# TensorE packs a graph's adjacency from the upper halves of the loaded f32 words, and ScalarE's pass over them only counts

## The chip, the cores and the metric

One NeuronCore of a Trainium2 chip runs the whole program. The metric is device time in microseconds (us) of one execution, median over several runs. The core has TensorE (PE, with its weight loads as PEld), VectorE (DVE), ScalarE (ACT), GpSimd (POOL) and the queue engine SyncE (SP), which here only issues transfers.

## The reference

Two graph layers over 4096 nodes with 256 features. The adjacency is a 4096x4096 f32 matrix of zeros and ones in which about one entry in a thousand is one (some four per row).

```python
h = relu(layernorm(x))
# layer 0: attention over the neighbours
node_att = softmax(h @ node_w, axis=0)
hw = h @ edge_w
e = where(adj > 0, hw @ hw.T, NEG_BIG)
out = adj * (node_att * softmax(e, axis=1)) @ (h @ weight)
x = x + out + bias
# layer 1: hyperbolic midpoint over the same neighbours
h = relu(layernorm(x))
XW = mobius_matvec(W1, h)
gamma = 2 / (1 - sum(XW * XW))
nom, denom = adj @ (gamma * XW), adj @ (gamma - 1)
alpha = adj.sum(axis=1)          # a count of ones: this is what ScalarE counts
x = x + expmap0(relu(logmap0(mobius_scalar_mul(alpha, midpoint(nom, denom)))))
```

## The kernel before

The kernel works on lists of edges instead of the dense matrix. The 32 blocks of 128 rows are taken in 8 groups of 4 (`GB`). Each block of the adjacency, 128x4096 f32 or 2 MB, is loaded once and is handled in two units of 2048 columns (`UNITS`), so a group has units 0 to 7, and units 2b and 2b+1 belong to its block b.

**The packing.** `unit_conv` (L614) is ScalarE's pass over a unit: it copies 128x2048 f32 to bf16 (`abf`, one buffer for each half of a block) and sums the row in the same instruction (`cnt`). `unit_pack` (L751) is TensorE's: 8 matmuls of 128x256 bf16 (L760), each with a diagonal of another power of two, add 16 column blocks into one PSUM tile, so that a row's neighbours stand there as a few large keys. A block's first matmul (L756) adds the column number and waits for the PSUM tile (`key`). `keys` on VectorE (L916 to L925) takes the sixteen largest keys of a row for two blocks at a time, and `edge_list` (from L951 on) turns them into edge numbers.

**The loads.** The adjacency lies in two SBUF buffers, `adu[:, 0]` and `adu[:, 1]`, for even and odd blocks. `load_block` (L598) is issued by SyncE; for block n it waits until ScalarE has passed over both units of block n-2. That is all that frees the buffer, since TensorE reads `abf`. `unit_conv` waits for the load, and for TensorE's packing of two units before, which frees `abf`. `unit_pack` waits for the conv of its unit.

**The first stage**, up to about 97 us, goes over the groups of x: load, layernorm, transposes (L233), products (L251), a split of the result in three bf16 parts. Beside it, group 0 of the adjacency is packed, one unit a step. SyncE's queue is written by hand there: for each group a store of h (L1646), the load of x two groups on (L1632), and after each odd group a block of the adjacency (L604). The queue is in order, so what stands behind a waiting entry waits with it.

**The second stage**, to about 440 us, is a pipeline in which every step handles four groups at once: it packs group n, makes the edge list of n-1 into one-hot matrices (L1018, L1021), takes the attention of n-2 (products L870 on TensorE, dots L1053 on VectorE, the neighbours' rows gathered by GpSimd's indirect transfers, L715), and aggregates n-3 (L821, L792). Groups 1 to 7 are packed in steps 1 to 7; the middle steps are a rolled loop. TensorE's order in a step is: transposes and aggregation, units 0 and 1, ten or so products L870, units 2 and 3, more products, units 4 and 5, more products, units 6 and 7, then sums by slot (L894) and the rest of the aggregation (L821). ScalarE does units 2 to 7 of the group in the middle of the step, and units 0 and 1 of the **next** group near its end.

**The last stage** is the second layer: products (L1565), a table, 160 gathers (L1387) and the aggregation L1438. It reads no adjacency.

Of the kernel before, what the change touches and what calls it, by code (L numbers as in the profile page):

```python
# [24 lines left out]
ACT = mybir.ActivationFunctionType  # L25
F32 = mybir.dt.float32
BF16 = mybir.dt.bfloat16
# [12 lines left out]
GB = 4  # L40
# [5 lines left out]
def gnn_program(nc, x, adj, weight, bias, node_w, edge_w, W1, out):  # L46
# [11 lines left out]
    KEY = 256  # L58
    BITS = N // KEY
    UNITS = 2  # L60
    UW = N // UNITS
# [12 lines left out]
    with ExitStack() as ctx:  # L74
# [38 lines left out]
        def arena(off, *shape, dt=F32):  # L113
            n = 1
            for s in shape:
                n *= s
            words = n if dt == F32 else (n + 1) // 2
            v = work[:, off:off + words]
            if dt != F32:
                v = v.bitcast(dt)  # L120
            if len(shape) == 2:
                v = v.rearrange("p (a b) -> p a b", a=shape[0])
            if len(shape) == 3:
                v = v.rearrange("p (a b c) -> p a b c", a=shape[0], b=shape[1])
            return v, off + words
# [198 lines left out]
        ew, o = arena(P0_AT, KD, D)  # L324
        ewT, o = arena(o, KD, D)
        res, o = arena(o, 2, GB, D)
        nw, o = arena(o, KD)
# [21 lines left out]
        hn, o = arena(0, NB, D)  # L349
        hnT, o = arena(o, KD, N)  # L350
        em, o = arena(o, N)
        ad, o = arena(o, N)
        pt, o = arena(o, 2, CH)
        stg, o = arena(o, D)
        gT, o = arena(o, KD, P)
        xr, o = arena(o, D)
        ag, o = arena(o, D)
        agT, o = arena(o, KD, P)
        sc, o = arena(o, 8)
# [99 lines left out]
        def ga_act(a):  # L459
# [21 lines left out]


        adu, o = arena(0, 2, UNITS, UW)
        abf, o = arena(o, UNITS, UW, dt=BF16)
        gat, o = arena(o, 2 * GT, D)
        gat = gat.rearrange("p (k n) d -> p k n d", k=2)
        wid, o = arena(o, BITS, P, dt=BF16)
        idb, o = arena(o, P, dt=BF16)
        iokb, o = arena(o, KEY, dt=BF16)
        upper, o = arena(o, P, dt=BF16)  # L490
        iow, o = arena(o, EW, dt=F16)
        iok, o = arena(o, KEY)
        posc, o = arena(o, TILES)
        t16, o = arena(o, 2, GB, SLOTS)
        ia, o = arena(o, GB, SLOTS)
        ib, o = arena(o, GB, SLOTS)
        wf, o = arena(o, GB, SLOTS)
        cf, o = arena(o, GB, SLOTS)
        tp, o = arena(o, GB, SLOTS)
        r1, o = arena(o, GB, SLOTS)  # L500
        e48, o = arena(o, GB, BPW * SLOTS)
        s16, o = arena(o, GB, SLOTS)
        nv, o = arena(o, 2, GB)
        nvb, o = arena(o, GB, dt=BF16)
        cnt, o = arena(o, 2, GB, UNITS)
        ends, o = arena(o, 2, GB)
        vt, o = arena(o, GB, 2 * SLOTS + 2, dt=F16)
        oh, o = arena(o, 2 * GT, SLOTS)
        oh = oh.rearrange("p (k n) s -> p k n s", k=2)
        rr, o = arena(o, GT)  # L510
        jt, o = arena(o, GT, SLOTS)
        jj, o = arena(o, GT)
        ixf, o = arena(o, 2, GT)
        ee, o = arena(o, 2, GT)
        es, o = arena(o, GB, SLOTS)
        sm, o = arena(o, 6, GB)
        pr, o = arena(o, GB, SLOTS)
        e3, o = arena(o, GT, 4, dt=BF16)
        m3, o = arena(o, GB, 4, dt=BF16)
        pe_, o = arena(o, GT)  # L520
        ot, o = arena(o, GT, P, dt=BF16)
        otp, o = arena(o, GT, P)
        am1, o = arena(o, GB, EW, dt=BF16)
# [22 lines left out]
        L = {n: sem("fa_" + n) for n in (  # L546
            "conv",
            "pack",
            "key",
            "nv",  # L550
            "start",
            "m",
            "v",
            "idx",
# [43 lines left out]
        def load_block(e, n, k):  # L598
            if isinstance(n, int) and n < 2:
                rows_n = adj[n * P:(n + 1) * P, :]  # L600
            else:
                e.wait_ge(L["conv"], UNITS * (n - 1))
                rows_n = adj[bass.ds(n * P, P), :]
            e.dma_start(adu[:, k, :, :].rearrange("p h n -> p (h n)"), rows_n).then_inc(L["adj"][k], 16)  # L604

# [7 lines left out]
        def unit_conv(a, g, k, u):  # L613
            b, h = u // UNITS, u % UNITS  # L614
            a.wait_ge(L["adj"][b % 2], 16 * (2 * g + b // 2 + 1))
            a.wait_ge(L["pack"], UNITS * GB * g + UNITS * b + h + 1)
            a.activation(abf[:, h, :], adu[:, b % 2, h, :], ACT.Copy,  # L617
                         accum_out=cnt[:, k, b, h:h + 1]).then_inc(L["conv"], 1)

        def early_act(a):  # L620
# [130 lines left out]
        def unit_pack(t, g, u, banks):  # L751
            b, h = u // UNITS, u % UNITS
            into = bank[banks[b % 2]]
            if h == 0:
                t.wait_ge(L["key"], GB * g + b + 1)
                t.matmul(into[:, 0:KEY], idb, iokb, start=True, stop=False)  # L756
            t.wait_ge(L["conv"], UNITS * GB * g + UNITS * b + h + 1)
            for m in range(BITS // UNITS):
                mm = h * BITS // UNITS + m
                last = t.matmul(into[:, 0:KEY], wid[:, mm, :], abf[:, h, m * KEY:(m + 1) * KEY],  # L760
                                start=False, stop=(mm == BITS - 1))
            last.then_inc(L["pack"], 1)

# [181 lines left out]
        def edge_list(d, g, k, at_):  # L945


                ti, tw = ia.bitcast(I32), ib.bitcast(I32)
                if at_:
                    d.wait_ge(L["es"], at_[0] + 1)  # L950
                    d.scalar_tensor_tensor(es, pr, -1e30, es_sums, ALU.mult, ALU.add)  # L951
                then(d, d.tensor_copy(ti, t16[:, k, :, :]))
                if at_:
                    d.tensor_reduce(sm[:, 0, :], es, AX, ALU.max)
                then(d, d.tensor_scalar(ti, ti, KEY - 1, None, ALU.bitwise_and))
                if at_:
                    d.tensor_scalar(sm[:, 1, :], sm[:, 0, :], -1.0, None, ALU.mult)
                    d.tensor_copy(m3[:, :, 0], sm[:, 0, :])
                d.tensor_copy(cf, ti)
                if at_:  # L960
                    d.drain().then_inc(L["smax"], 1)
                    d.tensor_tensor(sm[:, 4, :], sm[:, 0, :], m3[:, :, 0], ALU.subtract)
                else:
                    d.drain()
                then(d, d.tensor_tensor(wf, t16[:, k, :, :], cf, ALU.subtract))
                if at_:
                    d.tensor_copy(m3[:, :, 1], sm[:, 4, :])
                then(d, d.tensor_scalar(tp.bitcast(I32), wf.bitcast(I32), MASK, None, ALU.bitwise_and))
                if at_:
                    d.tensor_tensor(m3[:, :, 2], sm[:, 4, :], m3[:, :, 1], ALU.subtract)  # L970
                    d.drain().then_inc(L["m3"], 1)
                for v in range(BPW):
                    if v + 1 < BPW:
                        d.tensor_tensor(r1, (wf, r1)[v > 0], tp, ALU.subtract)
                    then(d, d.tensor_tensor(e48[:, :, v * SLOTS:(v + 1) * SLOTS], tp, cf, ALU.add))
                    if v + 1 < BPW:
                        then(d, d.tensor_scalar(tp.bitcast(I32), r1.bitcast(I32), MASK, None, ALU.bitwise_and))
                for b in range(GB):
                    d.max(s16[:, b, 0:8], e48[:, b, :])
                d.drain()  # L980
                for b in range(GB):
                    d.match_replace(e48[:, b, :], s16[:, b, 0:8], e48[:, b, :], -1.0)
                d.drain()
                for b in range(GB):
                    d.max(s16[:, b, 8:16], e48[:, b, :])
                d.drain()
                d.tensor_scalar(wf, s16, float(KEY), None, ALU.is_ge)
                d.tensor_scalar(tw, s16.bitcast(I32), 23, None, ALU.logical_shift_right)
                d.tensor_reduce(alpha[:, grp(g)], cnt[:, k, :, :], AX, ALU.add)
                then(d, d.tensor_copy(ti, s16))  # L990
                d.tensor_reduce(nv[:, k, :], wf, AX, ALU.add)
                then(d, d.tensor_scalar(ti, ti, KEY - 1, None, ALU.bitwise_and))
                d.tensor_copy(nvb, nv[:, k, :])
                d.drain().then_inc(L["nv"], 1)

                d.tensor_tensor(sm[:, 5, :], alpha[:, grp(g)], nv[:, k, :], ALU.not_equal)
                d.tensor_scalar(vt[:, :, 0:SLOTS], tw, EXP, None, ALU.subtract)
                d.tensor_copy(vt[:, :, SLOTS:2 * SLOTS], ti)
                d.drain()
# [840 lines left out]
```

## Time and profile before

| | us |
|---|---|
| median of 3 runs | 778.36 (775.69 to 782.87) |
| profiled execution, its time | 774.91 |
| its span, first to last instruction | 773.3 |
| granted TensorE clock, mean over the span | 0.817 of full speed |
| PE busy | 500.3 (65%) |
| DVE busy | 445.9 (58%) |
| POOL busy | 389.8 (50%) |
| ACT busy | 340.0 (44%) |

No engine is busy through the span: the time is set by chains that run from one engine to the next. So the busy shares say less than the chain that ended last, and the question for a change is which wait ends last in each step. Times in the rows count from the first instruction. A clock of 1.00 in a row is the upper of TensorE's two levels (2.4 GHz), 0.50 the lower (1.2 GHz).

### The profile page before, as it was taken

The numbers are of one execution on the slowest core, as the hardware profiler recorded it, in microseconds if no ns is written. First come the engines' busy times: TensorE is split into PE (matmuls) and PEld (weight loads), VectorE is DVE, ScalarE is ACT, GpSimd is POOL, SyncE is SP. The second block draws the span as 40 slices with busy tenths as digits, with TensorE's granted clock in tenths as the row PEclk, the third lists the DMA queues.
The fourth block names the chain that finished last, engine by engine and source line by source line (L and its number), as shares of the span: only waits on it lengthen the run. The fifth ranks groups of instructions, "written<-read, shape, count | busy, mean of one in ns | idle before, by whom it ended". The sixth has DMA issues, their size and how long they took to land.

```text
span 773.3 us, 12413 instructions
## 1 busy us (share of the span) xinstructions
PE 500.3 (65%) x3644; PEld 415.9 (54%) x3644; DVE 445.9 (58%) x1790; ACT 340.0 (44%) x706; POOL 389.8 (50%) x447
## 2 busy tenths in 40 slices
PE   4767463758797777879688778920676667555520
PEld 3556342647676666767677667820554455444420
DVE  3456858777876667787885776441233333333246
ACT  3666664556565346656314664770111111111136
POOL 4133537475756536565657200003777777777700
PEclk9887865969898897989898999985667676788775
DMA  8774579887878496685223100026444444444406
GB/s 320 269 252 158 186 263 361 303 289 273 295 259 305 127 343 210 262 295 208 79 76 99 47 1 1 2 85 182 106 102 103 106 103 104 103 103 103 103 23 218
DMA packets 39305, 132.02 MB, mean 171 GB/s; under 512 B 6608, under 2 KB 23888, under 8 KB 35152
## 3 DMA queue, kind: packets, MB, share of 16 engines
q1 hardware_dynamic: 22736, 84.87, 30.0%
q0 software_dynamic: 16512, 46.49, 22.1%
q8 instruction: 23, 0.38, 0.2%
q14 instruction: 34, 0.28, 0.1%
HBM read 118.69 MB, written 12.65 MB: 170 GB/s over the span
## 4 chain that ended last, share of the span: by engine, by line
PE 25%; DVE 18%; issue 14%; DMA 13%; ACT 11%; POOL 11%; DVEq 4%; ACTq 2%; POOLq 1%; SPq 1%
POOL work L1387 10%; PE bank L821 7%; DMA work<-in_adj 7%; PE bank L1438 7%; ACT work L617 4%; DMA front<-in_x 4%; PE bank L760 3%; PE bank L1565 2%; PE bank L792 2%; DVE gx L1614 2%; DVEq L1210 2%; ACT work L1451 1%; DVE work L1097 1%; DVE fs L1053 1%; DVE front L1021 1%
## 5 line engine op out<-in xcount | busy, mean ns | idle before, releaser
L715 POOL DMA_INDIRECT work<-table_h,work x160 | 166.1, 1038 | 102.7 <-issue 72.9
L1387 POOL DMA_INDIRECT work<-table_y,idx x160 | 156.6, 979 | 100.5 <-DMA table_y<-work 52.1
L1438 PE MATMUL bank<-work 128*128 128x257 f32 x320 | 115.7, 531 | 91.7 <-issue 48.1
L617 ACT ACTIVATE work<-work 128x2048 bf16<-128x2048 f32 x64 | 121.8, 1903 | 57.2 <-PE bank L760 27.6
L1438 PEld LDWEIGHTS bank<-work 128*128 128x128 f32 x320 | 82.9, 269 | 114.1 <-issue 50.2
L821 PE MATMUL bank<-work 128*128 128x128 f32 x640 | 96.4, 313 | 14.9 <-DVEq L1099 14.9
L821 PEld LDWEIGHTS bank<-work 128*128 128x128 f32 x640 | 90.3, 225 | 17.0 <-DVEq L1099 14.5
L1455 ACT ACTIVATE work<-bank 128x257 f32 x32 | 12.4, 386 | 176.3 <-PE bank L1438 176.3
L1401 DVE TENSOR_SCALAR work<-work 128x640 bf16<-128x640 f16 x32 | 13.0, 405 | 131.5 <-PE bank L1432 131.2
L760 PE MATMUL bank<-work 128*128 128x256 bf16 x512 | 73.8, 297 | 21.9 <-ACT work L617 21.9
L760 PEld LDWEIGHTS bank<-work 128*128 128x128 bf16 x512 | 52.2, 106 | 39.2 <-ACT work L617 28.3
L1053 DVE CUSTOM_DVE_ANT_0 fs<-work,bank 128x256 f32<-128x256 f32 x160 | 56.3, 417 | 8.7 <-PE bank L870 6.9
L870 PE MATMUL bank<-gx,front 128*128 128x256 bf16 (+1 forms) x480 | 56.4, 274 | 0.6 <-DVE work L1053 0.5
L657 ACT ACTIVATE front<-bank 128x256 f32<-128x256 f32 x32 | 12.3, 383 | 87.6 <-PE bank L821 87.6
L870 PEld LDWEIGHTS bank<-gx,front 128*128 128x128 bf16 x480 | 46.3, 98 | 8.0 <-DVE work L1053 0.8
L722 POOL TENSOR_TENSOR front<-front,bias_bc 128x256 f32<-128x256 f32 x32 | 22.7, 735 | 37.4 <-DMA front<-in_x 29.6
L251 PE MATMUL bank<-rhs_g,front 128*128 128x257 f32 x128 | 33.6, 420 | 6.0 <-DVEq L1805 6.0
L792 PE MATMUL bank<-w,front 128*128 128x256 f32 x128 | 33.2, 397 | 2.7 <-ACT front L657 2.7
L1681 POOL CAST gx<-work 128x256 f32 x16 | 6.3, 400 | 52.6 <-DVE work L1788 52.4
L251 PEld LDWEIGHTS bank<-rhs_g,front 128*128 128x128 f32 x128 | 26.6, 214 | 11.5 <-issue 7.2
L1565 PE MATMUL bank<-w,front 128*128 128x256 f32 x128 | 29.3, 382 | 4.2 <-ACTq L1533 3.9
L1402 DVE SCALAR_TENSOR_TENSOR work<-work 128x640 bf16<-128x640 f16 x32 | 28.5, 890 | 2.7
(252 smaller groups left out, 883.5 us busy)
## 6 DMA issues: line engine op xcount, KB each, us to landing
work<-in_adj SPq DMA_DIRECT2D x32, 2048.0 KB
table_y<-work SPq DMA_DIRECT2D x8, 520.0 KB, 5.8
front<-in_x SPq DMA_DIRECT2D x8, 512.0 KB, 5.6
table_h<-front SPq DMA_DIRECT2D x8, 512.0 KB, 4.1
front<-in_x POOLq DMA_DIRECT2D x8, 512.0 KB, 4.9
out<-gx SPq DMA_DIRECT2D x8, 512.0 KB, 3.2
work<-table_h,work POOLq DMA_INDIRECT x160, 4.5
work<-table_y,idx POOLq DMA_INDIRECT x160, 2.8
```

Of the source, the lines that this page charges most:

```text
L251: last = t.matmul(bank[2 + b][:, 0:n], hT[:, k, b, c, :], rhs[:, c, 0:n], start=(c == 0), stop=(c == KD - 1))
L617: a.activation(abf[:, h, :], adu[:, b % 2, h, :], ACT.Copy, accum_out=cnt[:, k, b, h:h + 1]).then_inc(L["conv"], 1)
L715: p.indirect_dma_start(gat[:, k, n, :], None, table_h, bass.IndirectOffsetOnAxis(ix[:, k, n:n + 1], 0)) \
L760: last = t.matmul(into[:, 0:KEY], wid[:, mm, :], abf[:, h, m * KEY:(m + 1) * KEY], start=False, stop=(mm == BITS - 1))
L792: last = t.matmul(bank[7 - b // 2][:, b % 2 * D:(b % 2 + 1) * D], aT[:, b % 2, c, :], w0[:, c, :], start=(c == 0), stop=(c == KD - 1))
L821: last = t.matmul(bank[4 + b % 2][:, c * P:(c + 1) * P], gat[:, k, n, c * P:(c + 1) * P], otp[:, n, :], start=(q == 0), stop=(q == TILES - 1))
L870: last = t.matmul(bank[EB[p % 3]][:, n % 2 * D:(n % 2 + 1) * D], am[:, k, b, q * P:(q + 1) * P], gx_b[:, at(g * GB + b), c * D:(c + 1) * D ...
L1053: dot = d.tensor_tensor_reduce(out=junk[:, n % 4, :], in0=gat[:, k, n, :], in1=bank[EB[p % 3]][:, n % 2 * D:(n % 2 + 1) * D], scale=1.0, s ...
L1387: p.indirect_dma_start(gt2[:, k, n % GT, :], None, table_y, bass.IndirectOffsetOnAxis(idx[:, n:n + 1], 0)) \
L1402: d.scalar_tensor_tensor(mm2[:, b % 2, :], iow2, se2[:, k, b:b + 1], mm1, ALU.is_ge, ALU.mult)
L1438: last = t.matmul(bank[4 + b % 2][:, 0:DY], otf[:, b % 2, q, :], gt2[:, k, b * TILES + q, 0:DY], start=(q == 0), stop=(q == TILES - 1))
L1565: last = t.matmul(bank[2 + b][:, 0:D], hT[:, g % 2, b, c, :], w1[:, c, :], start=(c == 0), stop=(c == KD - 1))
```

## The change

TensorE now reads the loaded f32 words themselves. The upper 16 bits of an f32 word are the bf16 number nearest below it, and exactly the number for 0.0 and 1.0; so `upper_half` is the f32 buffer seen as bf16, every second element. The matmuls have the same shape as before, but their moving operand has a pitch of two bf16 elements. `unit_pack` waits for the block's load instead of for ScalarE, once per block. ScalarE's pass stays with its copy, now into `counted`, which nobody reads; it waits for the load and for its own passes before. The f32 buffer is free for block n only when ScalarE **and** TensorE are through with block n-2, so `load_block` has a second wait. VectorE waits for the counts ahead of summing them.

```diff
-        abf, o = arena(o, UNITS, UW, dt=BF16)
+        upper_half = adu.rearrange("p k h n -> p (k h n)").bitcast(BF16).rearrange(
+            "p (k h n c) -> p k h n c", k=2, h=UNITS, c=2)[:, :, :, :, 1]
+        counted, o = arena(o, UNITS, UW, dt=BF16)
...
                 e.wait_ge(L["conv"], UNITS * (n - 1))
+                e.wait_ge(L["pack"], UNITS * n)
...
-            a.wait_ge(L["pack"], UNITS * GB * g + UNITS * b + h + 1)
-            a.activation(abf[:, h, :], adu[:, b % 2, h, :], ACT.Copy,
+            before = UNITS * GB * g + u - 1
+            if not isinstance(g, int) or before > 0:
+                a.wait_ge(L["conv"], before)
+            a.activation(counted[:, h, :], adu[:, b % 2, h, :], ACT.Copy,
...
-            t.wait_ge(L["conv"], UNITS * GB * g + UNITS * b + h + 1)
+            if h == 0:
+                t.wait_ge(L["adj"][b % 2], 16 * (2 * g + b // 2 + 1))
             for m in range(BITS // UNITS):
                 mm = h * BITS // UNITS + m
-                last = t.matmul(into[:, 0:KEY], wid[:, mm, :], abf[:, h, m * KEY:(m + 1) * KEY],
+                last = t.matmul(into[:, 0:KEY], wid[:, mm, :],
+                                upper_half[:, b % 2, h, m * KEY:(m + 1) * KEY],
                                 start=False, stop=(mm == BITS - 1))
...
+                d.wait_ge(L["conv"], UNITS * GB * (g + 1))
                 d.tensor_reduce(alpha[:, grp(g)], cnt[:, k, :, :], AX, ALU.add)
```

The semaphore `pack` starts at 2, so `UNITS * n` means that the 2(n-1) units of blocks up to n-2 are packed.

SyncE's queue in the first stage, before, around the load of block 3 (L604 is the adjacency, L1646 the store of h, L1632 the load of x):

```order
L604 DMA work<-in_adj 128x4096 [waits fa_conv]
L1646 DMA table_h<-front 128x4x256 [waits f0_h]
L1632 DMA front<-in_x 128x4x256 [waits f0_x_used]
L1646 DMA table_h<-front 128x4x256 [waits f0_h]
L1632 DMA front<-in_x 128x4x256 [waits f0_x_used]
L604 DMA work<-in_adj 128x4096 [waits fa_conv]
L1646 DMA table_h<-front 128x4x256 [waits f0_h]
L1632 DMA front<-in_x 128x4x256 [waits f0_x_used]
```

and the same place of the change (L607, L1654 and L1640 are the same three):

```order
L607 DMA work<-in_adj 128x4096 [waits fa_pack,fa_conv]
L1654 DMA table_h<-front 128x4x256 [waits f0_h]
L1640 DMA front<-in_x 128x4x256 [waits f0_x_used]
L1654 DMA table_h<-front 128x4x256 [waits f0_h]
L1640 DMA front<-in_x 128x4x256 [waits f0_x_used]
L607 DMA work<-in_adj 128x4096 [waits fa_pack,fa_conv]
L1654 DMA table_h<-front 128x4x256 [waits f0_h]
L1640 DMA front<-in_x 128x4x256 [waits f0_x_used]
```

No entry moved; the adjacency loads have a wait more, and the stores and loads of x behind them stand behind that wait too.

TensorE in a step of the second stage, before, from unit 2 on (L756 is a block's first matmul, L760 the packing, L870 the attention's products):

```order
L756 MATMUL bank<-work 128x256 [waits fa_key]
L760 MATMUL bank<-work 128x256 [waits fa_conv]
L760 MATMUL bank<-work 128x256 x7
L760 MATMUL bank<-work 128x256 [waits fa_conv]
L760 MATMUL bank<-work 128x256 x7
L870 MATMUL bank<-gx,front 128x256 [waits fa_dot]
```

and the same place of the change (L761, L766 and L877):

```order
L761 MATMUL bank<-work 128x256 [waits fa_key]
L766 MATMUL bank<-work 128x256 [waits fa_adj1]
L766 MATMUL bank<-work 128x256 x15
L877 MATMUL bank<-gx,front 128x256 [waits fa_dot]
```

The number of matmuls and their order stay. The two waits for ScalarE, one for each unit, became one for the load of the block.

## Rows read from the trace of the kernel before

**Rows 1.** The page's chain that ended last: shares of the span by line.

```profile
POOL work L1387 10%; PE bank L821 7%; DMA work<-in_adj 7%; PE bank L1438 7%; ACT work L617 4%; DMA front<-in_x 4%; PE bank L760 3%; PE bank L1565 2%; PE bank L792 2%; DVE gx L1614 2%; DVEq L1210 2%; ACT work L1451 1%; DVE work L1097 1%; DVE fs L1053 1%; DVE front L1021 1%
```

**Rows 2.** Who waited for whom: us in total, times, longest.

```profile
ACT work L617 <- PE bank L760: 27.6, 13, 3.5
PE bank L760 <- ACT work L617: 21.9, 20, 3.4
DVE ddum L916 <- PE bank L760: 19.8, 14, 5.2
SPq L604 <- ACT work L617: 282.3, 30, 23.1
```

**Rows 3.** Chain in order of time, step of group 6: start, us, what.

```profile
313.45 2.00 ACT work L617 x2
...
315.62 7.89 DMA work<-in_adj
...
327.57 1.06 PE bank L760 x8
```

**Rows 4.** TensorE's timeline, same step: start, us, line; idle time and releaser bracketed.

```profile
312.21 1.04 PE L760 MATMUL bank<-work 128*128 128x256 bf16 x8
...
316.47 1.91 PE L760 MATMUL bank<-work 128*128 128x256 bf16 x16
...
322.37 2.13 PE L870 MATMUL bank<-gx,front 128*128 x18
...
334.53 1.89 PE L792 MATMUL bank<-w,front 128*128 128x256 f32 x8
```

**Rows 5.** SyncE's timeline, group 6: the load of its block 2.

```profile
298.32 0.33 SPq L604 DMA_DIRECT2D work<-in_adj  x1
```

**Rows 6.** Stretches: us, engines' busy time (count), PEclk, DMA share, GB/s.

```profile
321.90:336.90 15.00, 13.09 (x170) 11.74 (x168) 12.04 (x65) 6.17 (x15) 8.38 (x9) 1.00 0.98 372
45.90:57.50 11.60, 8.27 (x44) 6.80 (x42) 5.75 (x23) 8.70 (x19) 4.13 (x8) 0.94 0.94 316
```

**Rows 7.** TensorE's timeline, units 1 and 7 of groups 3, 5 and 7.

```profile
176.50 1.04 PE L760 MATMUL bank<-work 128*128 128x256 bf16 x8
...
192.13 1.05 PE L760 MATMUL bank<-work 128*128 128x256 bf16 x8 [0.84 <-ACT work L617]
...
266.72 1.04 PE L760 MATMUL bank<-work 128*128 128x256 bf16 x8
...
282.57 3.66 PE L760 MATMUL bank<-work 128*128 128x256 bf16 x16 [3.44 <-ACT work L617]
...
353.77 1.04 PE L760 MATMUL bank<-work 128*128 128x256 bf16 x8
...
369.01 1.05 PE L760 MATMUL bank<-work 128*128 128x256 bf16 x8 [0.85 <-ACT work L617]
```

**Rows 8.** TensorE's timeline, groups 1 (first three) and 2.

```profile
104.37 3.62 PE L760 MATMUL bank<-work 128*128 128x256 bf16 x16
109.60 1.91 PE L760 MATMUL bank<-work 128*128 128x256 bf16 x16
...
114.75 1.05 PE L760 MATMUL bank<-work 128*128 128x256 bf16 x8 [0.84 <-ACT work L617]
...
131.68 3.62 PE L760 MATMUL bank<-work 128*128 128x256 bf16 x16
...
150.70 1.05 PE L760 MATMUL bank<-work 128*128 128x256 bf16 x8 [0.84 <-ACT work L617]
```

**Rows 9.** First stage, SyncE's timeline: load of block 3, load of x.

```profile
45.85 0.34 SPq L604 DMA_DIRECT2D work<-in_adj  x1
...
48.49 0.52 SPq L1632 DMA_DIRECT2D front<-in_x  x1
```

**Rows 10.** First stage, TensorE's timeline: unit 3 of group 0.

```profile
48.78 1.03 PE L760 MATMUL bank<-work 128*128 128x256 bf16 x8
```

**Rows 11.** Chain in order of time, first stage.

```profile
48.49 8.96 DMA front<-in_x
```

## What the change should do to the time

> **What bounds the kernel now.** I read the chain that ended last first, because no engine is busy through the span. Its shares by line [rows 1] put 7% on adjacency loads, 4% on ScalarE's pass L617, 3% on the packing L760 and 4% on loads of x: the change touches a chain that counts, not idle cover. Then I read who waited for whom [rows 2]. TensorE and ScalarE wait for each other around the packing (27.6 and 21.9 us), but what reaches VectorE, which carries the rest of a step, is 19.8 us in 14 waits. That is the most that quicker packing could give by itself. SyncE stood 282.3 us waiting for ScalarE's passes before issuing loads: the loads are gated by who frees the buffer, and this gate is what the change moves.
>
> Last, one step of the second stage in order of time [rows 3]: ScalarE passes over units 2 and 3 (from 313.45), SyncE issues block 3 at 315.62, the load takes 7.89 us, ScalarE passes over units 6 and 7, and unit 7 is packed from 327.57 to 328.63, for which VectorE's keys wait. From unit 1's end at 313.25 [rows 4] to unit 7's end are 15.4 us; the same distance is 15.6 us in group 3 and 15.3 us in group 7 [rows 7]. Block 2 plays no part in it, since it was issued at 298.32 [rows 5]: ScalarE had passed over block 0 a whole step ahead, long before TensorE packed it.
>
> **Part 1: TensorE no longer waits for ScalarE.** The pass over units 6 and 7 leaves the chain. By itself that would gain at most 1.9 us for unit 6 and 0.9 for unit 7 a step, less what VectorE needs anyway. It pays only if the data are there as early as before.
>
> **Part 2: the buffer is freed by TensorE too.** This takes the data away. Block 2 of a group now waits until unit 1 of the same group is packed, 313.25 in group 6 instead of 298.32: it goes from hidden to exposed, and block 3, which waits for unit 3 (316.47 + 1.91 = 318.38, [rows 4], before 315.62), queues up behind it. The new chain of a step, from unit 1's end: 0.2 us to issue; 8.0 us to the first use of block 2 (315.62 to 323.6 for block 3 before, [rows 3]); then block 3's own transfer. For its length I take a stretch in which blocks follow each other and gathers run beside them, as they will here: 15.0 us at 372 GB/s and a DMA share of 0.98 [rows 6], 5.6 MB, of which 9 gathers of 0.13 MB leave 4.4 MB, so some 7.15 us for a block of 2.1 MB. Then 16 matmuls for units 6 and 7 without a pause, 1.91 us [rows 4]. Sum 0.2 + 8.0 + 7.15 + 1.91 = 17.3 us, where it was 15.4. What stands ahead on TensorE, units 4 and 5 (1.9) and the products (2.13), fits in the 7.15. Group by group, from unit 1's end [rows 4, 7, 8]:
> - group 6: 313.25 + 17.3 = 330.5 for 328.6, +1.9. Group 7: 354.8 + 17.3 = 372.1 for 370.1, +2.0. Group 3: 177.5 + 17.3 = 194.8 for 193.2, +1.6. Group 4, like these, +1.8. Together +7.3.
> - group 5: 267.8 + 17.3 = 285.0 for 286.2. Before, this step had slow packs (3.66 us for 16) and a load that took 10.3; with the same trouble it would lose as the others do. Between -1.2 and +1.9 I take +0.4.
> - group 2, whose first packs run at the lower clock: 135.3 + 17.3 = 152.6 for 151.75, +0.8.
> - group 1: TensorE packs units 2 and 3 late (to 107.99), so block 3 is alone: 107.99 + 0.2 + 8.0 + 1.9 = 118.1 for 115.8, +2.3. Its block 2, issued at about 100.6, is usable at 108.6, before the pack at 109.60: hidden by 1 us.
>
> Sum for the second stage: +10.8 us.
>
> **Part 3: SyncE's queue in the first stage.** Block 3 was issued at 45.85 and now waits for unit 3, packed from 48.78 to 49.81 [rows 9, 10]: 4.1 us later. Behind it in the queue stand a store of h and a load of x that is on the chain (8.96 us, landing at 57.5, [rows 11]). Its issue slips from 48.49 to about 50.9, at least 2.4 us; but it lands behind block 3 in the same queue, and the transfers were at 0.94 of their share through that stretch [rows 6], so it slips by the full 4.1. I take +4.1. Blocks 4 and 5 slip too, by 8 and 3 us, but they are first used 17 us or more after their new issue, and a load takes 8.
>
> **Part 4: the clock.** TensorE stands still before unit 6 for about 3.1 us now (products end at 321.45 + 1.91 + 2.13 = 325.5, data at 328.6). The one step that had such a wait before, 3.44 us in group 5, shows its 16 packs at 3.66 us instead of 1.91 [rows 7], the lower of the two levels: +1.75 us. If none of the seven groups meets it, 0; if all, +12.3. I take one or two, +2.5.
>
> **Part 5: the pitch of two elements.** No row has a bf16 moving operand at a pitch. Bounds: nothing, or the pace of an f32 matmul, which also takes one word of 4 bytes for each column: L792 takes 1.89 us for 8, L760 1.91 for 16 [rows 4], so +0.11 us a matmul, 0.9 a unit. I take nothing, because the f32 product is itself issued in two records of half the pace, which tells of arithmetic and not of reading. A slower read is a rival below. The Trainium skill, page "Advanced Engine Details and Errata", section "SBUF Cachelines", says that reading stays at full performance with at least two hits in each line of 16 bytes; a pitch of 4 bytes makes four. By that rule the price is nothing, by the f32 row some 43 us in all; no trace here shows it.
>
> **Hidden at no cost.** ScalarE's pass keeps its length. Units 6 and 7 are now counted from about 328.6 to 332.5; the next that ScalarE has to do, L657, comes after TensorE's aggregation, which itself moves to about 334. VectorE's new wait for the counts falls due some 5 us after that. If either cover went, the price would be 1 to 2 us a step.
>
> **Sum.** 10.8 + 4.1 + 2.5 = +17.4 us against the profiled execution's 774.9, so 792.3. The median of before is 3.5 us above it: 795.
>
> **Rivals.**
> - *The pitch costs.* Each unit takes up to 0.9 us more. On the chain of a step: units 0 and 1 (+1.7) and 6 and 7 (+1.7), 3.5 a step, seven steps 24; plus about four units in the first stage, 3.5. With the 17.4: up to 45, so 823. For it: no row shows a free pitch. Against: the f32 pace explains itself otherwise. 0.17.
> - *The later loads land soon enough.* If a block with no gathers beside it lands in 6 instead of 8 us (between 313 and 318 GpSimd gathers nothing) and the next follows 6 us later, a step ends at 313.25 + 0.2 + 6 + 6 + 1.9 = 327.4, so VectorE's own work decides and the second stage neither gains nor loses; the first stage's +4.1 stays: 782. Against: block 3 alone took 7.89, and rates near 370 GB/s are the most the rows show over a long stretch. 0.17.
> - *The other side: what goes is more than what comes.* The mechanism is VectorE's waits for the packs, 19.8 us in all [rows 2]. If the loads were in time in every step, and SyncE's first-stage slip fell in slack, up to these 19.8 would go: 759 at the least, 768 for half. The point from which it decides is that block 3 is usable before about 326 in group 6; my sum says 328.6. 0.05.
> - *Forecast*, exposed loads: 0.61.
>
> **How the numbers follow.** Differences under 1% (8 us) can't be told from no change. The forecast is 795, its own range 785 (no clock loss, the short end of the queue's slip, group 5 gaining) to 807 (clock loss in all groups). To leave no more than 2 in 10 out, the range reaches to 781, which takes in the second rival, and to 812, which takes in the cheaper part of the first. Slower than 786 by the cases: forecast 0.60 of 0.61, the pitch 0.17, of the second rival nearly nothing: 0.78. Within 1%: 0.17. Faster: 0.05.
>
> **What would show it.** The adjacency's block 2 of a group is issued right after unit 1's pack and unit 4 waits for it; unit 6 waits for a load instead of ScalarE; no wait of TensorE for L622 is left; VectorE's waits for the packs grow from 19.8 towards 35 us. In the first stage block 3's load stands near 50.0 and statistics of x start near 61.6 instead of 57.5. 16 packs still take 1.91 us at clock 1.00: at 3.6 the pitch costs. The prediction is wrong if two loads in a row come in well under 15 us, or if VectorE had other work up to the packs' later end.

## The result, and the profile after

The changed kernel takes 793.77 us (median of 4 runs, 792.76 to 796.14), the kernel before, measured beside it, 779.08. The ratio is 1.019, with a 95% interval of 1.014 to 1.025. The forecast was 795. The medians grew by 14.7 us, where the forecast put 16.6 to 17.4 on top of the kernel before. The profiled execution spans 791.0 us for 773.3, which is 17.7 us more, at a granted clock of 0.812 for 0.817.

The chain that ended last, by line, on the page of the changed kernel (compare [rows 1]):

```profile
POOL work L1395 10%; DMA work<-in_adj 8%; PE bank L828 8%; PE bank L1446 7%; PE bank L766 6%; DMA front<-in_x 5%; PE bank L1573 2%; PE bank L799 2%; DVE fs L1061 2%; PE bank L877 2%; DVE gx L1622 2%; PE bank L251 2%; DVEq L1218 1%; ACT work L1459 1%; DVE work L1105 1%
```

ScalarE's pass, 4% before, is no longer among the lines that the page lists. The packing (L766, before L760) has doubled its share, and the loads of the adjacency and of x have one point more each. Who waited for whom in the changed kernel (us in total, times, longest):

```profile
ACT work L622 <- DMA work<-in_adj: 83.4, 16, 9.9
...
PE bank L766 <- DMA work<-in_adj: 27.5, 13, 6.1
...
DVE ddum L923 <- PE bank L766: 21.8, 12, 10.7
...
DVE fs L1061 <- PE bank L877: 20.8, 12, 4.0
```

For the packing TensorE no longer waits for ScalarE, and it waits 27.5 us for loads. VectorE's wait for the packs, 19.8 us in [rows 2], is hardly longer; but its dots (L1061, L1053 before) now wait 20.8 us for TensorE's products, where the kernel before shows 6.9. The same step as in [rows 3], group 6, in the changed kernel's chain in order of time (start, us, what):

```profile
322.29 0.91 PE bank L766 x8
323.19 3.27 PE bank L877 x30
...
326.58 1.83 PE bank L766 x16
...
328.57 10.46 DMA work<-in_adj
...
339.07 2.43 PE bank L766 x16
```

and SyncE's timeline for that group's block 2, which stood at 298.32 in [rows 5]:

```profile
323.38 0.33 SPq L607 DMA_DIRECT2D work<-in_adj  x1
```

Block 2 is issued 0.2 us after unit 1 is packed, as the new wait makes it. Block 3 is issued after unit 3, flies behind block 2, and is used 10.46 us later. From unit 1's end (323.2) to unit 7's (341.5) are 18.3 us, for 15.4 before. TensorE's timeline of the same step shows both waits:

```profile
331.34 1.99 PE L766 MATMUL bank<-work 128*128 128x256 bf16 x16 [1.18 <-DMA work<-in_adj]
333.17 2.12 PE L877 MATMUL bank<-gx,front 128*128 x18
335.13 0.27 PE L761 MATMUL bank<-work 128*128 128x256 bf16 x1
339.07 2.43 PE L766 MATMUL bank<-work 128*128 128x256 bf16 x16 [3.66 <-DMA work<-in_adj]
```

A good marker of the steps is the small matmul L829 (L836 in the changed kernel), which starts when a group's edge list is counted. The rows for groups 4 and 5, first of the kernel before, then of the changed one:

```profile
244.46 0.18 PE L829 MATMUL bank<-work 128*128 128x4 bf16 x1 [1.75 <-DVEq L994]
...
296.27 0.19 PE L829 MATMUL bank<-work 128*128 128x4 bf16 x1 [1.75 <-DVEq L994]
```

```profile
260.31 0.18 PE L836 MATMUL bank<-work 128*128 128x4 bf16 x1 [1.64 <-DVEq L1002]
...
305.87 0.18 PE L836 MATMUL bank<-work 128*128 128x4 bf16 x1 [1.80 <-DVEq L1002]
```

With the same rows for all groups, the 17.7 us by which the span grew stand as follows:

| stretch, up to the marker of | before, us | changed, us | difference | forecast |
|---|---|---|---|---|
| group 0 (first stage) | 96.55 | 99.78 | +3.2 | +4.1 |
| group 1 | 28.44 | 34.43 | +6.0 | +2.3 |
| group 2 | 37.58 | 37.92 | +0.3 | +0.8 |
| group 3 | 40.67 | 43.66 | +3.0 | +1.6 |
| group 4 | 41.22 | 44.52 | +3.3 | +1.8 |
| group 5 | 51.81 | 45.56 | -6.3 | +0.4 |
| group 6 | 42.38 | 45.94 | +3.6 | +1.9 |
| group 7 | 41.80 | 45.82 | +4.0 | +2.0 |
| to the end | 392.85 | 393.37 | +0.5 | 0 |

(The forecast had +2.5 for the clock beside these, not shared out.)

### The profile page after: what moved, and what is told of

It is laid out like the page before. It is cut to its first block, busy times and chain, and to the rows that moved or that the text cites. A ratio compares the mean times of both kernels' runs of the same rounds, so it can differ in the third digit from the quotient of the medians.

```text
span 791.0 us, 12406 instructions
## 1 busy us (share of the span) xinstructions
PE 505.6 (64%) x3644; PEld 418.0 (53%) x3644; DVE 447.9 (57%) x1790; ACT 339.1 (43%) x706; POOL 385.7 (49%) x447
## 4 chain that ended last, share of the span: by engine, by line
PE 31%; DVE 18%; DMA 14%; issue 12%; POOL 10%; ACT 7%; DVEq 4%; ACTq 1%; POOLq 1%; SPq 1%
POOL work L1395 10%; DMA work<-in_adj 8%; PE bank L828 8%; PE bank L1446 7%; PE bank L766 6%; DMA front<-in_x 5%; PE bank L1573 2%; PE bank L799 2%; DVE fs L1061 2%; PE bank L877 2%; DVE gx L1622 2%; PE bank L251 2%; DVEq L1218 1%; ACT work L1459 1%; DVE work L1105 1%
## 5 line engine op out<-in xcount | busy, mean ns | idle before, releaser
L720 POOL DMA_INDIRECT work<-table_h,work x160 | 162.0, 1012 | 122.4 <-issue 72.9
L622 ACT ACTIVATE work<-work 128x2048 bf16<-128x2048 f32 x64 | 121.7, 1903 | 88.9 <-DMA work<-in_adj 83.4
L1446 PEld LDWEIGHTS bank<-work 128*128 128x128 f32 x320 | 83.3, 270 | 115.9 <-issue 52.8
L828 PEld LDWEIGHTS bank<-work 128*128 128x128 f32 x640 | 91.9, 228 | 18.4 <-DVEq L1107 15.9
L766 PE MATMUL bank<-work 128*128 128x256 bf16 x512 | 76.8, 307 | 27.5 <-DMA work<-in_adj 27.5
L766 PEld LDWEIGHTS bank<-work 128*128 128x128 bf16 x512 | 53.5, 107 | 45.8 <-DMA work<-in_adj 30.6
L1061 DVE CUSTOM_DVE_ANT_0 fs<-work,bank 128x256 f32<-128x256 f32 x160 | 56.3, 418 | 22.5 <-PE bank L877 20.8
L877 PE MATMUL bank<-gx,front 128*128 128x256 bf16 (+1 forms) x480 | 57.3, 276 | 0.6 <-DVE work L1061 0.5
L877 PEld LDWEIGHTS bank<-gx,front 128*128 128x128 bf16 x480 | 46.9, 99 | 8.9 <-DVE work L1061 0.8
L662 ACT ACTIVATE front<-bank 128x256 f32<-128x256 f32 x32 | 12.3, 383 | 72.9 <-PE bank L828 72.9
```

Source lines behind the costliest of these rows:

```text
L622: a.activation(counted[:, h, :], adu[:, b % 2, h, :], ACT.Copy, accum_out=cnt[:, k, b, h:h + 1]).then_inc(L["conv"], 1)
L720: p.indirect_dma_start(gat[:, k, n, :], None, table_h, bass.IndirectOffsetOnAxis(ix[:, k, n:n + 1], 0)) \
L766: last = t.matmul(into[:, 0:KEY], wid[:, mm, :], upper_half[:, b % 2, h, m * KEY:(m + 1) * KEY], start=False, stop=(mm == BITS - 1))
L828: last = t.matmul(bank[4 + b % 2][:, c * P:(c + 1) * P], gat[:, k, n, c * P:(c + 1) * P], otp[:, n, :], start=(q == 0), stop=(q == TILES - 1))
L877: last = t.matmul(bank[EB[p % 3]][:, n % 2 * D:(n % 2 + 1) * D], am[:, k, b, q * P:(q + 1) * P], gx_b[:, at(g * GB + b), c * D:(c + 1) * D ...
L1061: dot = d.tensor_tensor_reduce(out=junk[:, n % 4, :], in0=gat[:, k, n, :], in1=bank[EB[p % 3]][:, n % 2 * D:(n % 2 + 1) * D], scale=1.0, s ...
```

## The experiments

The theory: the change costs what it costs because the f32 buffer is freed later, so that loads which were hidden are exposed. The rivals: the pitch of the read costs, the lost clock costs, or the transfers' rate is the bound. Step n is, from here on, the time from the marker of group n-1 to that of group n.

**1. The later free alone, on the kernel before.** In `load_block`:

```diff
                 e.wait_ge(L["conv"], UNITS * (n - 1))
+                e.wait_ge(L["pack"], UNITS * n)
```

> The kernel before with one line more: the load of block n also waits until TensorE has packed block n-2. TensorE still reads ScalarE's contiguous bf16 copy. Theory (later loads are the cost): block 2 of a group is issued after unit 1's pack as in the change, and now ScalarE's passes over units 6 and 7 stand behind the load as well, so a step ends 2 to 3 us later than in the change: 805 to 815 us. Rival (the pitch is the cost): nothing of the change's price is here, some 779 to 783 us. Rival (the price is the clock that TensorE loses while it waits): close to the change, 790 to 796.

Measured: 815.16 us, ratio 1.048 (1.042 to 1.055). The price of the whole change, and more, is there without any pitch. TensorE's timeline, group 6:

```profile
355.36 3.76 PE L761 MATMUL bank<-work 128*128 128x256 bf16 x16 [3.17 <-ACT work L618]
358.94 2.15 PE L871 MATMUL bank<-gx,front 128*128 x18
...
363.20 1.05 PE L761 MATMUL bank<-work 128*128 128x256 bf16 x8 [2.00 <-ACT work L618]
365.09 1.05 PE L761 MATMUL bank<-work 128*128 128x256 bf16 x8 [0.84 <-ACT work L618]
```

ScalarE's passes stand between load and packs again. Against this kernel the changed one is 21 us faster: that is about what part 1 of the prediction, TensorE no longer behind ScalarE, is worth once the loads are late. So the change is the sum of two large terms: some 36 us for the later free of the buffer, and some 21 us back.

**2. The later free in the first stage alone.** The same line, but only where the block's number is a constant, that is for blocks 2 to 5:

```diff
                 e.wait_ge(L["conv"], UNITS * (n - 1))
+                if isinstance(n, int):
+                    e.wait_ge(L["pack"], UNITS * n)
```

> As e1, but the second wait only on the blocks that are loaded in the first stage and at its end (2 to 5); the loop's loads wait for ScalarE alone. Theory: only the load of x behind block 3 slips: the first stage ends 3 to 4 us later and the rest keeps its length, 781 to 784 us. Rival (first-stage slip is absorbed by slack later): 779.

Measured: 784.47 us, ratio 1.007 (1.004 to 1.011): +5.7, a little over what was expected, and it isn't absorbed. In the profiled execution, the slowest of the ten, the marker of group 0 stands at 104.22, 7.7 us later than before. SyncE's timeline:

```profile
53.78 0.34 SPq L606 DMA_DIRECT2D work<-in_adj  x1
54.16 0.43 SPq L1648 DMA_DIRECT2D table_h<-front  x1
54.64 0.51 SPq L1634 DMA_DIRECT2D front<-in_x  x1
```

Block 3 goes 7.9 us later than in [rows 9], the load of x behind it 6.1 us later. Here block 2 slips as well, since TensorE packs unit 1 only after ScalarE's pass over it; in the changed kernel it packs ahead of that. So this kernel shows that the slip reaches the end, but not the size that it has in the change.

**3. A contiguous read in the changed kernel.**

```diff
         upper_half = adu.rearrange("p k h n -> p (k h n)").bitcast(BF16).rearrange(
-            "p (k h n c) -> p k h n c", k=2, h=UNITS, c=2)[:, :, :, :, 1]
+            "p (k h c n) -> p k h c n", k=2, h=UNITS, c=2)[:, :, :, 1, :]
...
-            p.tensor_copy(flag[:, :], badc[:, 1:2])
+            p.memset(flag[:, :], 0)
```

> The changed kernel with the packing's moving operand read contiguously from the same buffer: the second half of each unit's 4096 bf16 elements in place of every second one, with the same waits and the same count of matmuls. It packs other elements, so its edge lists are not the graph's, and the flag that would start the general path is set to zero. Theory: the pitch is free, so 791 to 797 us as the change. Rival (pitch costs): 16 packs take less than in the change and the time falls towards 780.

Measured: 802.2 us, ratio 1.034 (1.027 to 1.040), outside the expected 791 to 797 and on the side that neither theory had. In total time the run is inconclusive: with other edge lists, the gathers fetch other rows, and what that does to the transfers wasn't tried by itself. In its profiled execution step 5 takes 50.7 us for 45.6 in the changed kernel, more than the 4.8 us by which its span is longer; experiment 11 is about that step. Its packs can be read all the same, since their shape is the same: 16 of them at the upper clock, group 6,

```profile
338.33 1.92 PE L766 MATMUL bank<-work 128*128 128x256 bf16 x16 [0.95 <-DMA work<-in_adj]
```

against 1.99 in the changed kernel. The pitch costs 0.004 us a matmul, not 0.11.

**4. The same waits, with and without the pitch.** The changed kernel, TensorE behind ScalarE's pass again, so that it differs from experiment 1 in what TensorE reads (and in that ScalarE no longer waits for the packing):

```diff
-            if h == 0:
-                t.wait_ge(L["adj"][b % 2], 16 * (2 * g + b // 2 + 1))
+            t.wait_ge(L["conv"], UNITS * GB * g + UNITS * b + h + 1)
```

> The changed kernel in which TensorE waits for ScalarE's pass over each unit again, as before, but still reads the f32 words at a pitch of two. It differs from e1_gate_only in what TensorE reads alone (and in that ScalarE no longer waits for the packing). Theory (the pitch is free, as its 0.11 us a matmul in the probe say): as e1_gate_only, 1.04 to 1.055 times the kernel before, 810 to 820 us. Rival (the pitch costs in the kernel, where other engines read SBUF too): 825 or more.

Measured: 813.63 us, ratio 1.045 (1.040 to 1.050), against 1.048 (1.042 to 1.055). No difference can be told: in the kernel, too, the pitch of two shows no cost. From the changed kernel this one differs in TensorE's waits alone, and it is 19.9 us slower, which confirms what part 1 is worth.

**5. How far a pitch is free.** Rows of matmuls where TensorE stands idle ahead of the last stage's gathers, at pitches of 1 (to get the clock up), then 1, 2, 4, 8, 16, 1, 2, 4, 8. The one execution took 835.98 us; only the lengths of the rows are read. The row at a pitch of 2:

```diff
+            flat_b = front[:, 0, :].bitcast(BF16)
+            read = flat_b[:, 0:512].rearrange("p (n c) -> p n c", c=2)[:, :, 0]
+            for _ in range(32):
+                t.matmul(bank[2][:, 0:256], flat_b[:, 0:P], read, start=True, stop=True)
...
```

> The changed kernel with rows of matmuls added where TensorE is idle, ahead of the last stage's gathers: 96 to get the clock up, then 32 of 128x256 bf16 each at a pitch of 1, 2, 4, 8 and 16 elements of the moving operand, then 1, 2, 4, 8 again. Only their length is looked at. If reading is free down to two elements in 16 bytes: pitches 1, 2 and 4 at 0.11 us a matmul at the upper clock, 8 and 16 longer. If a pitch costs at once: pitch 2 at up to 0.22 us.

TensorE's timeline (start, us, line; each row is 32 matmuls at one pitch, in the order given):

```profile
561.42 3.66 PE L1442 MATMUL bank<-front 128*128 128x256 bf16 x32
564.91 3.79 PE L1446 MATMUL bank<-front 128*128 128x256 bf16 x32
568.54 7.42 PE L1450 MATMUL bank<-front 128*128 128x256 bf16 x32
575.78 14.63 PE L1454 MATMUL bank<-front 128*128 128x256 bf16 x32
590.23 14.90 PE L1458 MATMUL bank<-front 128*128 128x256 bf16 x32
604.95 5.05 PE L1462 MATMUL bank<-front 128*128 128x256 bf16 x32
609.84 3.79 PE L1466 MATMUL bank<-front 128*128 128x256 bf16 x32
613.47 7.42 PE L1470 MATMUL bank<-front 128*128 128x256 bf16 x32
```

From one row's start to the next, divided by 32: 0.109 us a matmul at pitch 1, 0.113 at 2, 0.226 at 4, 0.452 at 8, 0.460 at 16. Pitch 2 is as good as free, as expected; pitch 4 was expected to be free and takes twice the time. The prediction cited the Trainium skill, page "Advanced Engine Details and Errata", section "SBUF Cachelines": full performance with two hits or more in a line of 16 bytes. For TensorE's moving read the measurement differs: two hits (pitch 4) take double. What fits is a cost of 1.77 ns for each 16 bytes touched, worked out from these rows: 64 of them 0.113, 128 of them 0.226, 256 of them 0.452, and at pitch 16, still 256, 0.460. At pitch 1 there are 32, 0.057 by this cost, and the measured 0.109 is another limit. Pitch 2 sits just at the edge. Other shapes and types weren't tried, so 16 bytes as the unit is argued from the place where the cost stops growing, not shown by itself.

**6. Half loads in the changed kernel.** Each block in two transfers of 1 MB with a semaphore each; each waits for its own half of the buffer. SyncE's loop is written out.

```diff
-            e.dma_start(adu[:, k, :, :].rearrange("p h n -> p (h n)"), rows_n).then_inc(L["adj"][k], 16)
+            for h in range(UNITS):
+                cols = slice(h * UW, (h + 1) * UW)
...
+                    e.wait_ge(L["conv"], UNITS * (n - 2) + h + 1)
+                    e.wait_ge(L["pack"], UNITS * (n - 1) + h + 1)
+                    rows_n = adj[bass.ds(n * P, P), cols]
+                e.dma_start(adu[:, k, h, :], rows_n).then_inc(L["adj"][k][h], 16)
```

> The changed kernel with each block of the adjacency loaded as two units of 1 MB, each with its own semaphore, and each issued when its own half of the buffer is free; SyncE's loop is written out, so its waits are on constants. Theory (the cost is the exposed load of blocks 2 and 3): units 4 and 5 are on their way as soon as units 0 and 1 are packed and 1 MB lands in some 5 us instead of 9, so unit 4 no longer waits, unit 6 waits 1 us or less, and a step's distance from unit 1 to unit 7 falls from 17.3 to 14 to 15.5 us. Seven steps give back 15 us or more: 772 to 783 us, at or a little under before. Rival (the transfers' rate is the bound, halves land in the same time): 790 to 795.

Measured: 770.73 us, ratio 0.989 (0.985 to 0.994). The same bytes and the same pitch, freed and asked for in finer pieces, give back all that the change cost, and some: the time lies a little below the expected 772 to 783. Whether the smaller transfers or their earlier issue does it isn't separated. TensorE's timeline, group 6:

```profile
309.19 1.07 PE L766 MATMUL bank<-work 128*128 128x256 bf16 x8
...
317.06 1.98 PE L766 MATMUL bank<-work 128*128 128x256 bf16 x16
318.88 2.13 PE L877 MATMUL bank<-gx,front 128*128 x18
320.84 0.27 PE L762 MATMUL bank<-work 128*128 128x256 bf16 x1
320.95 1.07 PE L766 MATMUL bank<-work 128*128 128x256 bf16 x8
323.51 1.08 PE L766 MATMUL bank<-work 128*128 128x256 bf16 x8 [1.48 <-DMA work<-in_adj]
```

Units 4 and 5 (317.06) and 6 wait for no load; only unit 7 does, 1.48 us. From unit 1's end to unit 7's are 14.3 us here; groups 5 and 7 have 13.8 and 15.5, groups 3 and 4, at 17.2 and 16.6, lie above what was expected. The transfers' rate isn't the bound: the same bytes come in earlier.

**7. Another order in SyncE's queue, in the changed kernel.** The first stage's blocks 2, 3, 4 go behind the next loads of x:

```diff
-                if g % 2:
-                    load_block(e, g // 2 + 2, g // 2 % 2)
+                if g >= 2 and g % 2 == 0:
+                    load_block(e, g // 2 + 1, (g // 2 + 1) % 2)
+            load_block(e, 5, 1)
```

> The changed kernel with the adjacency loads of the first stage put one group later in SyncE's queue: blocks 2, 3 and 4 behind the loads of x for groups 4 and 6 and behind the store of group 6, so no load of x stands or flies behind a block of the adjacency after the first two. Theory: the loads of x at 31 and 50 us land in 4 to 5 us instead of 8.5 and 10.2, the first stage ends 6 to 10 us earlier, the second keeps its length: 784 to 789 us. Rival (first stage bound elsewhere): 793.

Measured: 781.04 us, ratio 1.005 (1.002 to 1.009), 11 us less than the changed kernel by the ratios and 13 by the medians, more than expected. The marker of group 0 stands at 88.46 us instead of 99.78. Of these 11.3 us, 2.3 are there as soon as the first load of x behind blocks 0 and 1 has landed (23.24 for 25.59), ahead of where the order differs. The rest, 9 us, is more than the new wait had added to the stage (3.2), so a part of it must be a cost that the old order had without the new wait. How large that part was in the kernel before isn't shown, since this order alone wasn't run on it; experiments 9 and 10 bear on it.

**8. Half loads and the other order together, in the changed kernel.**

> The edits of the last two together. Theory: the gains add, they lie in different stages: 764 to 776 us. Rival (the first stage's gain is lost in later waits): 772 to 783, as with half loads alone.

Measured: 765.22 us, ratio 0.983 (0.979 to 0.987), the fastest median here with experiment 12. Of the 11 to 13 us that the order alone gave, some 5 are left on top of the half loads. That is inside the expected range, but the gains didn't add: their sum would have been about 759.

**9. and 10. The same two edits on the kernel before**, which has no second wait to put on the halves.

> The kernel before with the adjacency loaded in units of 1 MB, nothing else. In it unit 7's load still waits for ScalarE's pass over unit 3, and unit 7's pack for another pass. Theory: the load leaves the chain of a step here too, but two passes of ScalarE stay in it, so a step's distance from unit 1 to unit 7 falls from 15.4 to 13.5 to 14.5 us: 766 to 776 us. Rival (before wasn't bound by its load): 776 to 780.

> The kernel before with half loads and the other order in SyncE's queue: what e6_half_order is, without the change itself. It tells what the change is worth once its loads are in time. Theory: VectorE has other work up to about 0.8 us before unit 7's pack in the kernel before, so the two are close: 760 to 772 us here against 765.2 with the change, within 1%. Rival (the change frees TensorE and ScalarE of each other and so gains on its own): 772 or more here.

Measured: 771.34 us with half loads, ratio 0.991 (0.988 to 0.994), and 769.52 us with both, 0.988 (0.984 to 0.992). So with half loads the change neither costs nor gives anything that can be told in the whole time: 0.989 against 0.991, and 0.983 against 0.988 with intervals that overlap. By stages the first of these equalities is a balance. With half loads alone, the changed kernel's steps 3 and 4 take 43.5 and 44.0 us against 40.2 and 41.6 without the change, and its first stage 97.1 against 93.2, while its step 5 takes 42.9 against 49.3. Step 5 is the subject of experiment 11. The order gives little here: 1.8 us in the medians, with intervals that overlap, and 3.2 us in the first stage (93.24 to 90.02). In the kernel before with half loads, the distance from unit 1 to unit 7 falls to 13.1 to 13.8 us in groups 2 to 7, but from unit 7 to the marker it then takes 11.1 to 12.5 instead of 10.0 to 10.8: VectorE has its own work there. In group 6 unit 7 is packed 13.1 us after unit 1, and VectorE is busy with the dots and what follows them until 14.6 us after it (323.69, from unit 1's end at 309.11). This is the case that the second rival had in mind, in which VectorE's own work decides; it had unit 7 packed after 14.15 us.

**11. Without the jump back, on the kernel before.** Step 5 was 52 us long, ten more than its neighbours, and 6 us shorter in the changed kernel. The second stage's loop is rolled, and between steps 4 and 5 every engine jumps back. The chain in order of time shows a stretch at that point in which VectorE waits for nothing that the profile knows, first in the kernel before, then in the changed one:

```profile
248.63 0.08 DVEq L151
248.70 5.61 issue
254.31 0.07 DVEq L151
```

```profile
264.51 0.08 DVEq L151
264.58 2.95 issue
267.53 0.07 DVEq L151
```

The edit writes the loop out, on the four engines:

```diff
-            staged(a, body, 1)
+            staged(a, body, 1, rolled=False)
```

> The kernel before with the second stage's loop written out on all engines, so there is no jump back between steps 4 and 5. Theory (step 5 is longer than its neighbours, 52 against 42 us, because the engines fetch code at the jump back while the DMA engines are full of block 22 and gathers): step 5 falls to 42 to 45 us, 769 to 773 us in all. Rival (the long step is due to something else, or code must be fetched all the same): 776 to 780.

Measured: 768.19 us, ratio 0.987 (0.983 to 0.992), a little below the expected 769. The markers of groups 4 and 5 in its TensorE timeline:

```profile
244.41 0.18 PE L829 MATMUL bank<-work 128*128 128x4 bf16 x1 [2.10 <-DVEq L994]
...
285.44 0.18 PE L829 MATMUL bank<-work 128*128 128x4 bf16 x1 [1.74 <-DVEq L994]
```

The step takes 41.0 us for 51.8, and that is 10.8 of the 12.4 us by which the span is shorter; the medians differ by 10.1. So the jump back costs about 10 us in the kernel before. In the changed kernel it costs less. One reason could be that block 22 isn't in flight then: it was issued at 246 before, and at 279 after the change. The other rolled runs speak for it only in part. Where block 22 may go before unit 1 of its group is packed (before, and experiments 2, 9 and 10), step 5 is 7.5 to 11.3 us longer than the mean of steps 4 and 6. Where it waits for the packing, that is nothing to 2.7 us in six of the runs, but 3.5 in experiment 8 and 6.1 in experiment 3. No run separates the cause, and why VectorE stands without a named wait stays open.

**12. Both edits and no loop, on the changed kernel.**

> e6_half_order with the loop written out. Theory: the same 4 to 8 us come off here: 757 to 762 us, the best version. Rival: 765, as without.

Measured: 765.23 us, ratio 0.984 (0.978 to 0.990): the same as with the loop, not 757 to 762. The runs of the two overlap (761.5 to 768.6 and 764.8 to 771.8). Its profiled execution has step 5 at 41.3 us where that of experiment 8 has 47.2. But that one is the slowest of experiment 8's five, 6.6 us above their median, so the long step may not be in the other four; no trace of them tells. The kernel before with half loads, the other order and no loop wasn't run, so what the change would give beside it isn't known.

## Why the prediction was right

The time, its sign and the mechanism came out: 793.8 for 795. Experiment 1 shows the cost of the late free without any pitch, experiment 4 that the pitch adds none, and experiment 6 that the cost goes when the buffer is freed and filled in halves. That the sum came so close is luck in part, since errors of some 10 us in each direction cancel in it, 6.7 of them in group 5. Its own arithmetic is also off in three places: 792.3 + 3.5 is 795.8, not 795; the low end of its own range comes out at about 789, not 785; and the "some 43 us" for the pitch follows from none of its terms (64 units at 0.9 us are 57 us of TensorE's time, and its rival puts 27.5 us of them on the chain). None of these changes what was forecast. Point by point:

- *Part 1, TensorE off ScalarE.* Right: no wait of L766 for L622 is left, and experiments 1 and 4 put its worth at 21 and 20 us where loads are late.
- *Part 2, the exposed loads.* The chain was the right one, and the forecast of 17.3 us from unit 1 to unit 7 holds well: 18.1, 17.3, 17.3, 18.3 and 17.4 in groups 3 to 7, 16.9 in group 2. Steps 3, 4, 6 and 7 still grew by 3.0 to 4.0 us instead of 1.6 to 2.0. From unit 1's end to unit 7's they grew by 1.9 to 2.9 us; the rest came from outside the stretch that was summed: 0.3 to 0.9 us from the last marker to unit 1, and 0.2 to 0.9 from unit 7 to the marker. The step that failed is "What stands ahead on TensorE, units 4 and 5 (1.9) and the products (2.13), fits in the 7.15". On TensorE it does; it overlooked that the wait for block 2 delays the products behind unit 5 as well, and with them VectorE's dots, which now wait 20.8 us. In group 7 the chain goes by unit 5, products and dots, not by unit 7; in group 6 it goes by block 3 and unit 7, as forecast. The forecast sign "from 19.8 towards 35 us" for VectorE's waits for the packs failed with it: they came to 21.8, and the waits for packs and dots together went from 26.7 to 42.6. Group 1 lost 6.0 instead of 2.3, because its block 3 was used 9.6 us after its issue instead of 8.0, and its 16 packs took 3.6 us.
- *Part 3, SyncE's queue.* The mechanism is right, the size was a little high: +3.2 for +4.1. Of the 3.2, 1.5 are there already when block 2 is issued (29.94 for 28.49), and not by the new wait, since unit 1 was packed by 28.75: the first load of x behind blocks 0 and 1 took 14.3 us for 13.1. Block 3 went at 49.61, near the forecast 50.0. The load of x behind it ended, and its statistics began, at 60.7, not 61.6. Experiment 2 shows the same coupling at a larger size: block 3 7.9 us later, the first stage 7.7 us longer.
- *Part 4, the clock.* Undersized and in the wrong place. "One or two" groups at 1.75 us were taken; all or most of the packs ran at the lower level in four pairs of units where they had not before: units 4 and 5 of groups 3, 4 and 7, and units 6 and 7 of group 1. Together they took 5.7 us longer than at the upper level, while the slow pair of group 5 (3.66 us before) took 1.99. How much of it is on the chain isn't shown. The row for group 7, TensorE's timeline of the changed kernel:

```profile
378.14 3.49 PE L766 MATMUL bank<-work 128*128 128x256 bf16 x16 [2.26 <-DMA work<-in_adj]
```

- *Part 5, the pitch.* Right: 0.004 us a matmul.
- *Hidden at no cost.* Right: in the list of who waited for whom no engine waits for L622, and L662 waits for TensorE alone.
- *Group 5.* The forecast put -1.2 to +1.9 and it came out at -6.3. From unit 1 to unit 7 it gained 1.2 us, the low end of what was forecast; the other 5.1 us lie between the marker of group 4 and unit 1, where the jump back is. The row of the long load in the kernel before was seen, the jump back not. Without this gain the time would have been about 800, since the steps of groups 1, 3, 4, 6 and 7 were forecast too low by 1.4 to 3.7 us each. The median hits 795 because these errors cancel; the range would have held it either way.

## What to carry to other kernels

When a consumer is moved from a copy to the original buffer, the copy's second service goes: it had let the buffer be refilled a whole step ahead. Look up when the next load into that buffer was issued, and when it will be, and set what that costs against the wait removed. Here it was some 36 us against some 21, and the larger term decided the sign. Where it turns bad, finer pieces (half the bytes, a semaphore each) can bring it back, as they did here; a third buffer wasn't tried. And when loads of two kinds share an in-order queue, try the ones on the chain first: it gave 11 us in the changed kernel, and 2 us that can't be told from nothing in the kernel before with half loads.

## What the runs showed of the hardware that was not expected

- A strided moving read of bf16 on TensorE was free at a pitch of 2 elements (0.113 us a matmul for 0.109), took twice the time at 4 and four times at 8 and 16, as if each 16 bytes touched cost 1.77 ns. At pitches of 8 and 16 elements the matmuls take 0.45 us at either level of the clock: the stretches of experiment 5 (us, PE busy, PEld busy and the others, PEclk, DMA share, GB/s), for 8, 8 and 16, are

```profile
575.80:582.00 6.20, 6.20 (x15) 1.64 (x14) 0.00 (x0) 0.00 (x0) 4.73 (x5) 0.88 0.43 107
582.00:590.20 8.20, 8.20 (x19) 2.26 (x18) 0.00 (x0) 0.00 (x0) 6.09 (x7) 0.50 0.47 107
590.20:604.50 14.30, 14.30 (x33) 3.85 (x32) 0.00 (x0) 0.00 (x0) 7.14 (x8) 0.50 0.35 84
```

  TensorE shows as busy throughout, and the granted clock falls to the lower level all the same.
- The jump back of a long rolled loop cost the kernel before about 10 us once; for 5.6 us of it the profile names no wait of VectorE. In the other rolled kernels here the step with the jump was between nothing and 11.3 us longer than its neighbours.
